# A three-stage transformer block on one core: a second buffer for a residual sum, element-wise steps moved between engines, and new instruction orders

### What is the reference?

```python
def reference(x, ctx, mask, ...):
    x = x + xattn(layernorm(x), ctx, mask)   # stage B: cross attention, 16 heads of 16, gated
    x = x + attn(layernorm(x))               # stage D: causal self attention over 32 rows
    x = x + ffn(layernorm(x))                # stage C: gated feed-forward, 256 -> 704 -> 256
    return x

def xattn(h, mem, mask):
    h = rmsnorm(h, norm_w)
    q, k, v = h @ wq.T, mem @ wk.T, mem @ wv.T
    a = softmax(where(mask, q k^T * scale, -inf)); a = nan_to_num(a, 0)
    return sigmoid(h @ wg.T) * ((a @ v) @ wo.T)

def attn(x):                                 # ternary weights, 16 query heads on 4 key heads
    q, k, v = split(x @ tern(w_qkv).T)
    q, k = rope(rms_norm(q)) * q_gain, rope(rms_norm(k))
    y = softmax(causal(q k^T / 4)) @ v
    return rms_norm(y) @ tern(w_proj).T

def act_quant(x):
    s = 127 / clip(max(abs(x)), 1e-5)
    return clip(round(x * s), -128, 127) / s

def ffn(x):                                  # act_quant ahead of each product, ternary weights
    h = silu(act_quant(x) @ w1q.T) * (act_quant(x) @ w3q.T)
    return act_quant(h) @ w2q.T
```

### What was edited?

- `x2` gets two buffers, chosen by the tile's parity; D_pj then waits for the output step two indices back instead of one.
- For the indices of the drain (`LATE` = 16 and above) ScalarE does what VectorE did: the rounding of the quantized input (D_xi), of the hidden activations (C_hb), the key masks (D_kT), and for index 16 the masking of the even heads (B_comb).
- For index 16 the subtraction of the maximum and the product with the reciprocal in the self attention's softmax (D_s3, D_p3) run on GpSimd.
- For all tiles the columns `zs`, `kap` (D_ks) and `osc` (C_osc) are made by GpSimd instead of VectorE; the semaphores are renumbered to suit.
- The key mask's row `mrow` is made by VectorE instead of GpSimd.
- The lists of steps are new on all five queues, some accumulator banks are others, and the numbers of fillers differ. Of the lists, only the parts around index 17 are shown (TensorE first, then VectorE).

```diff
@@ -48,6 +48,7 @@
 FF = 704
 FC = [(0, 256), (256, 256), (512, 192)]
 FH, END = 384, TILES + 2
+LATE = TILES
 FK = (FF + P - 1) // P
 LN_EPS, RMS_EPS, RMS_EPS_B = 1e-5, 1e-6, 1.1920929e-07
 NEG = 1.0e30
...
@@ -60,14 +61,14 @@
 
 
 BANK = {
-    "V1": (6,), "V2": (3,), "V3": (2,), "V4": (1,), "B_O": (0,), "B_oT": (2,), "B_wo": (0,), "B_xT": (5,),
+    "V1": (6,), "V2": (3,), "V3": (2,), "V4": (1,), "B_O": (0,), "B_oT": (5,), "B_wo": (5,), "B_xT": (5,),
     "B_qkv": (5,), "D_QT": (1,), "D_kT": (5,), "D_S": (0, 1), "D_PV": (3,), "D_yT": (6,), "D_pj": (6,), "C_xT": (2,),
     "C_z0": (6,), "C_z1": (2,), "C_z2": (6,), "C_hT": (2,), "C_y": (2,), "GATE": (6,), "Q_h": (2,), "Q_q": (4,),
     "PT00": (3,), "PT01": (4,), "PT10": (4,), "PT11": (1,), "PT20": (1,), "PT21": (3,), "PT30": (5,), "PT31": (6,),
-    "FS0": (5,), "TT0": (5,), "TT1": (6,), "TT2": (6,), "TT3": (5,), "FS1": (0,), "FS2": (2,), "B_st": (3,),
-    "S0": (3, 2, 0, 4), "S1": (2, 5, 3, 4), "S2": (5, 2, 1, 0), "S3": (3, 1, 4, 0), "P_h": (0,), "P_q": (1,),
-    "P_k0": (2,), "P_k1": (3,), "P_v": (4,), "P_vx": (5,), "K00": (5,), "K10": (1,), "K20": (5,), "K01": (1,),
-    "K11": (5,), "K21": (0,), "P_kx": (6,), "E_z2": (0,), "E_y": (3,), "E_hT": (1,),
+    "FS0": (0,), "TT0": (2,), "TT1": (6,), "TT2": (3,), "TT3": (2,), "FS1": (6,), "FS2": (2,), "B_st": (3,),
+    "S0": (3, 2, 0, 4), "S1": (5, 2, 3, 4), "S2": (5, 2, 1, 0), "S3": (3, 1, 4, 0), "P_h": (0,), "P_q": (1,),
+    "P_k0": (2,), "P_k1": (3,), "P_v": (4,), "P_vx": (5,), "K00": (6,), "K10": (1,), "K20": (5,), "K01": (5,),
+    "K11": (0,), "K21": (0,), "P_kx": (6,), "E_z2": (0,), "E_y": (3,), "E_hT": (1,),
 }
 
 
...
-            (16, "D_S"), (16, "C_xT"), (16, "B_oT"), (16, "C_z", 0), (16, "B_wo"), (16, "C_z", 1), (16, "C_z", 2),
-            (16, "B_xT"), (16, "B_qkv"), (16, "D_PV"), (16, "D_yT"), (16, "C_hT"), (16, "C_y"), (17, "D_QT"),
-            (17, "D_kT"), (16, "D_pj"), (17, "D_S"), (17, "C_xT"), (17, "C_z", 0), (17, "C_z", 1), (17, "C_z", 2),
-            (17, "D_PV"), (17, "D_yT"), (17, "C_hT"), (17, "C_y"), (17, "D_pj"), (18, "C_xT"), (18, "C_z", 0),
...
+            (16, "C_z", 2), (16, "B_xT"), (16, "B_qkv"), (16, "D_PV"), (16, "D_yT"), (16, "C_hT"), (16, "D_pj"),
+            (17, "D_kT"), (17, "D_QT"), (16, "C_y"), (17, "D_S"), (17, "C_xT"), (17, "C_z", 0), (17, "C_z", 1),
+            (17, "C_z", 2), (17, "D_PV"), (17, "D_yT"), (17, "D_pj"), (17, "C_hT"), (17, "C_y"), (18, "C_xT"),
...
-            (17, "C_q", 0), (17, "C_q", 1), (17, "C_q", 2), (17, "D_yT"), (17, "C_y"), (17, "D_pj"),
-            (17, "D_xstats"), (17, "D_xq", 0), (17, "D_xq", 1), (17, "D_xq", 2), (18, "C_z", 0), (18, "C_h", 0),
...
+            (17, "C_z", 2), (17, "C_h", 2), (17, "C_q", 0), (17, "C_q", 1), (17, "D_yT"), (17, "C_q", 2),
+            (17, "D_pj"), (17, "D_xstats"), (17, "D_xq", 0), (17, "D_xq", 1), (17, "C_y"), (17, "D_xq", 2),
...
-FIRST, LAST = 11, 11
+FIRST, LAST = 12, 12
...
 SPARE = {
-    (16, "B_oT", 0): 5, (16, "C_z", 2): 5, (16, "B_xT", 0): 8, (16, "B_qkv", 0): 11, (16, "D_PV", 0): 8,
-    (16, "D_yT", 0): 3, (16, "C_hT", 0): 17, (16, "C_y", 0): 10, (17, "C_xT", 0): 35, (17, "C_z", 0): 5,
-    (17, "C_z", 2): 9, (17, "D_yT", 0): 8, (17, "C_hT", 0): 21, (17, "C_y", 0): 10, (18, "C_xT", 0): 37,
-    (18, "C_z", 0): 5, (18, "C_hT", 0): 51, (18, "C_y", 0): 2,
+    (16, "D_kT"): 3, (16, "D_S"): 4, (16, "C_z", 2): 3, (16, "B_xT"): 8, (16, "B_qkv"): 11, (16, "D_PV"): 19,
+    (16, "D_yT"): 3, (16, "C_hT"): 12, (17, "D_kT"): 3, (17, "D_S"): 1, (17, "C_xT"): 19, (17, "C_z", 0): 12,
+    (17, "C_z", 2): 9, (17, "D_yT"): 8, (17, "D_pj"): 14, (17, "C_hT"): 4, (17, "C_y"): 10, (18, "C_xT"): 12,
+    (18, "C_z", 0): 5, (18, "C_hT"): 49, (18, "C_y"): 4,
 }
 OWN = {
-    (16, "B_O"): 16,
+
 }
 
 
...
@@ -751,7 +755,7 @@
         ys, ysq = prep[:, 16 * P:18 * P], prep[:, 18 * P:20 * P]
         yss, yv, yr = sb("yss", [P, 1]), sb("yv", [P, 1]), sb("yr", [P, 1])
         yT = [sb("yTh", [P, 2, P], F32R), sb("yTl", [P, 2, P], F32R)]
-        x2 = prep[:, 20 * P:22 * P]
+        x2 = [prep[:, n * P:(n + 2) * P] for n in (20, 26)]
 
         bs2, mv2, rv2, rs2 = sb("bs2", [P, 6]), sb("mv2", [P, 2]), sb("rv2", [P, 1]), sb("rs2", [P, 1])
         xf, xi = sb("xf", [P, D]), sb("xi", [P, D])
...
@@ -821,11 +825,10 @@
         B_pv, B_ys, B_yss, B_yv, B_yr = sig("B_pv"), sig("B_ys"), sig("B_yss"), sig("B_yv"), sig("B_yr")
         B_yTp, B_yTh, B_yTl, B_pp, B_x2 = sig("B_yTp"), sig("B_yTh"), sig("B_yTl"), sig("B_pp"), sig("B_x2")
 
-        C_st = sig("C_st", 10)
-        C_v, C_r, C_cl = sig("C_v"), sig("C_r"), sig("C_cl")
+        C_st, C_po, C_os = sig("C_st", 8), sig("C_po", 5), sig("C_os")
         C_xp, C_xT, C_zp, C_th, C_zu, C_h = sig("C_xp"), sig("C_xT"), sig("C_zp", 3), sig("C_th", 3), sig("C_zu", 3), sig("C_h", 3)
-        C_q = sig("C_q", 7)
-        E_q, E_p, E_T = sig("E_q"), sig("E_p"), sig("E_T")
+        C_q = sig("C_q", 6)
+        E_h, E_q, E_p, E_T = sig("E_h"), sig("E_q"), sig("E_p"), sig("E_T")
         C_hp, C_hT, C_yp, C_yo = sig("C_hp"), sig("C_hT"), sig("C_yp"), sig("C_yo")
 
 
...
@@ -1026,8 +1035,6 @@
 
             pool.wait_ge(L_tab, 16)
             q_root(0)
-            pool.wait_ge(L_mask, 16)
-            g.tensor_scalar(mrow[:, :], mask8[:, :], 1.0, -NEG, ALU.subtract, ALU.mult).then_inc(W_mb, 1)
             ct_lo(0, 0)
             ct_lo(0, 1)
             for b in range(BT):
...
@@ -1097,10 +1104,39 @@
                         root(i1 - 1, B_yss, i1, yss[:, :], yv[:, :], yr[:, :], 1.0 / D, RMS_EPS_B, B_yv, B_yr)
                     elif k == "D_xroot":
                         if due(i1 - 1):
-                            pool.wait_ge(C_st, 10 * i1 - 10)
-                        root(i1 - 1, C_st, (i1 - 1) * 10 + 2, mv2[:, 1:2], rv2[:, :], rs2[:, :], 1.0, LN_EPS, C_v, C_r)
-                        pool.wait_ge(C_r, i1)
-                        g.tensor_scalar(cl2[:, :], rv2[:, :], rs2[:, :], 1e-5 / 127.0, ALU.mult, ALU.mult).then_inc(C_cl, 1)
+                            pool.wait_ge(C_st, 8 * i1 - 11)
+                        pool.wait_ge(C_st, 8 * i1 - 6)
+                        g.tensor_scalar(rv2[:, :], mv2[:, 1:2], 1.0, LN_EPS, ALU.mult, ALU.add).then_inc(C_po, 1)
+                        pool.wait_ge(C_po, 5 * i1 - 4)
+                        g.tensor_tensor(rs2[:, :], rv2[:, :], halfneg[:, 0:1], ALU.pow).then_inc(C_po, 1)
+                        pool.wait_ge(C_po, 5 * i1 - 3)
+                        g.tensor_scalar(cl2[:, :], rv2[:, :], rs2[:, :], 1e-5 / 127.0, ALU.mult, ALU.mult).then_inc(C_po, 1)
+                    elif k == "D_ks":
+
+                        pool.wait_ge(C_st, 8 * i1 - 3)
+                        if due(3 * i1 - 3):
+                            pool.wait_ge(C_th, 3 * i1 - 3)
+                        pool.wait_ge(C_po, 5 * i1 - 3)
+                        g.tensor_scalar(zs[:, :], amc[:, :], rs2[:, :], fk[:, 0:1], ALU.mult, ALU.mult).then_inc(C_po, 1)
+                        pool.wait_ge(C_po, 5 * i1 - 1)
+                        if due(6 * i1 - 8):
+                            pool.wait_ge(C_q, 6 * i1 - 8)
+                        g.tensor_scalar(kap[:, :], zs[:, :], zs[:, :], fk[:, 3:4], ALU.mult, ALU.mult).then_inc(C_po, 1)
+                    elif k == "C_osc":
+
+                        pool.wait_ge(C_q, 6 * i1 - 10)
+                        if due(i1 - 2):
+                            pool.wait_ge(C_yo, i1 - 2)
+                        g.tensor_scalar(osc[:, :], hmc[:, :], fk[:, 2:3], 1.0, ALU.mult, ALU.mult).then_inc(C_os, 1)
+                    elif k == "D_s3":
+
+                        pool.wait_ge(B_mx, i1)
+                        g.tensor_tensor(sc2, sc2, mx2[:, :].unsqueeze(2).to_broadcast([P, BT * KV, S]),
+                                        ALU.subtract).then_inc(B_s3, 1)
+                    elif k == "D_p3":
+                        pool.wait_ge(B_rc2, i1)
+                        g.tensor_tensor(pr2, pr2, rd2[:, :].unsqueeze(2).to_broadcast([P, BT * KV, S]),
+                                        ALU.mult).then_inc(B_p3, 1)
 
             run("pool", body)
 
...
@@ -1271,6 +1307,29 @@
                             act.wait_ge(B_sp, i1 - 1)
                         copy(qTs.rearrange("p b s q -> p s b q"),
                              xb("D_QT")[:, 0:D].rearrange("p (s b q) -> p s b q", s=2, b=BT)).then_inc(B_qTs, 1)
+                    elif k == "B_comb":
+
+                        act.wait_ge(A_pv, 4 * i)
+                        act.wait_ge(B_op, i - 1)
+                        sc.activation(fl(oe), ops[:, :, 0:S], ACT.Copy, scale=tab[:, C_EVEN:C_EVEN + 1]).then_inc(B_oe, 1)
+                    elif k == "D_kT":
+                        act.wait_ge(B_kTp, i1)
+                        act.wait_ge(B_sp, i1 - 1)
+                        for j in range(2):
+                            last = sc.activation(kbd[:, :, j, :], xb("D_kT")[:, 0:P].rearrange("p (b k) -> p b k", b=BT), ACT.Copy,
```

(167 more changed lines are left out.)

726 lines of the change are left out of this document (333 added, 393 removed), and 118 rows, old and new, of the table SCHEDULE.

### What did one profiled run look like?

How to read it: one execution, slowest core, us unless ns; L and a number is a source line. 1 busy time by engine, 2 the same in 40 slices (tenths; PEclk the granted TensorE clock), 3 DMA queues, 4 the chain that set the end, 5 groups by cost and what they waited for, 6 DMA issues and landing times. The chain is left out here.

```text
span 521.4 us, 20574 instructions
## 1 busy us (share of the span) xinstructions
PE 509.7 (98%) x7233; PEld 426.8 (82%) x7233; DVE 434.5 (83%) x1411; ACT 413.5 (79%) x1148; POOL 298.2 (57%) x519
## 2 busy tenths in 40 slices
PE   7999999999999999999999999999999999999997
PEld 6788888787888888788888888787788888787776
DVE  2498686988989897989989897988979897999975
ACT  4899999887989797888979797986979888693322
POOL 3546766575582947566574848566484937352410
PEclk8999999999999999999999999999999999999999
DMA  7754223033323213133141413232523023000000
GB/s 232 240 184 131 76 64 106 14 96 93 116 54 67 92 37 112 42 75 105 59 119 57 122 54 98 87 78 54 132 66 94 23 77 75 23 13 25 24 13 10
DMA packets 42804, 42.20 MB, mean 81 GB/s; under 512 B 16080, under 2 KB 33488, under 8 KB 42704
## 3 DMA queue, kind: packets, MB, share of 16 engines
q1 hardware_dynamic: 42704, 40.90, 27.7%
HBM read 38.13 MB, written 2.75 MB: 78 GB/s over the span
## 5 line engine op out<-in xcount | busy, mean ns | idle before, releaser
L1224 ACT ACTIVATE pr<-sm,nb 128x257 f32<-128x257 f32 x256 | 129.5, 511 | 7.6 <-DVE nb L1469 4.7
L1469 DVE CUSTOM_DVE_ANT_0 sm<-x_ps,mbias 128x257 f32<-128x257 f32 x256 | 100.0, 419 | 21.7 <-PE x_ps L1814 19.7
L995 POOL TENSOR_TENSOR cTl<-cx,cTh 128x512 fp32r<-128x512 f32 x64 | 83.0, 1305 | 46.0 <-ACT cTh L1113 38.8
L1113 ACT ACTIVATE pt<-x_ps 128x512 f32<-128x512 f32 x112 | 63.9, 599 | 9.6 <-PE x_ps L1824 9.2
L1824 PE MATMUL x_ps<-tab,pr 128*128 128x128 f32 x512 | 70.0, 274 | 0.0
L1824 PEld LDWEIGHTS x_ps<-tab,pr 128*128 128x128 f32 x512 | 58.7, 141 | 5.4 <-issue 0.8
L1003 POOL TENSOR_TENSOR sr<-sv,halfneg 128x20 f32<-128x20 f32 x16 | 58.1, 3634 | 1.3
L1694 PE MATMUL x_ps<-wvTh,cTh 128*128 128x256 f32 x256 | 56.0, 300 | 0.2 <-issue 0.2
L1694 PE MATMUL x_ps<-wvTh,cTl 128*128 128x256 f32 x256 | 51.3, 282 | 0.0
L1694 PE MATMUL x_ps<-wvTl,cTh 128*128 128x256 f32 x256 | 51.3, 282 | 0.0
L1224 ACT ACTIVATION_READ_ACCUMULATOR pr<-sm,nb 128x1 f32 x256 | 50.9, 199 | 0.0
(11 more groups left out here) (212 smaller groups left out, 1266.5 us busy)
## 6 DMA issues: line engine op xcount, KB each, us to landing
cx<-in_ctx SPq DMA_DIRECT2D x64, 256.0 KB, 3.5
mbias<-mask_bias SPq DMA_DIRECT2D x64, 128.5 KB, 3.6
xq<-in_x SPq DMA_DIRECT2D x16, 128.0 KB, 3.3
xr<-in_x SPq DMA_DIRECT2D x16, 128.0 KB, 2.5
vx<-end_values SPq DMA_DIRECT2D x64, 32.0 KB, 2.4
wraw<-self_values SPq DMA_DIRECT2D x64, 32.0 KB, 2.0
out<-prep SPq DMA_DIRECT2D x16, 128.0 KB, 2.3
fraw<-in_L_ffn_w SPq DMA_DIRECT2D x2, 704.0 KB, 6.7
```

The costliest lines, as they stand in the source:

```text
L995: g.tensor_tensor(cT[1][:, :, b % BT, :], cx[:, b % BT, :, :], cT[0][:, :, b % BT, :].bitcast(F32), ALU.subtract).then_inc(A_ctl, 1)
L1113: return sc.activation(dst, src, ACT.Copy)
L1224: sc.activation(pr[:, b % 2, gr, :], sm[:, b % 2, gr, :], ACT.Exp, bias=nb[:, n:n + 1], scale=-1.0, accum_out=st[:, 0, b, gr:gr + 1]).then ...
L1469: v.tensor_tensor_reduce(out=sm[:, b % 2, gr, :], in0=xb(f"S{b}", gr)[:, 0:LK], in1=mbias[:, b, :], scale=1.0, scalar=0.1 * NEG, op0=ALU.a ...
```

### How fast was the old version?

| what | before |
|---|---|
| time, median of 3 | 522.09 us |
| profiled execution, its own time | 523.19 us |
| its span on the core | 521.4 us |
| granted TensorE clock, mean | 0.997 |
| TensorE busy | 509.7 us (98%) |
| VectorE busy | 434.5 us (83%) |
| ScalarE busy | 413.5 us (79%) |
| GpSimd busy | 298.2 us (57%) |

### What was predicted before the run?

The prediction took TensorE to bound the streaming of tiles and VectorE the drain. It summed 1 us for streaming, 3 for moved work and 2.5 for the projection: 6.5 off 522.1, about 515.5 us, range 509 to 521.

### What happened to the run time?

Run time went down by 0.52%.

The changed kernel took 519.73 us (median of 20, 517.69 to 521.96) where the kernel before took 522.2 us (median of 20 beside it): a ratio of 0.9948, 95% interval 0.993 to 0.9966. That is 2.7 us by the ratio; 6.6 us had been forecast. The profiled execution took 518.8 us, its span 517.0 us, at a mean granted clock of 0.997.

What follows compares the result with a forecast made beforehand.

Steps and rivals of the forecast that it cites:

- Faster: Whole kernel: the change makes it faster, chance 0.83, against 0.07 for the same and 0.10 for slower.
- 1 us in all, with the earlier mask row: While tiles stream: TensorE sets the pace, so the change wins at most its idle time, 1 us in all.
- The drain, 5.5 us forecast: Drain, paced by VectorE: 3 us from work moved off it and 2.5 us from the earlier last projection.
- The order of the last projection: Drain, last tile: projection goes ahead of its predecessor's second feed-forward product, saving about 2.5 us.
- the moves off VectorE: Drain: 6 to 7 us of VectorE time goes to ScalarE and GpSimd; half, 3 us, shortens the chain.
- The rival, new waits in TensorE's in-order list while tiles stream: Reordered streaming: 1 us of waits in each of 13 tiles outweighs the drain, about 528 us; slower had chance 0.10.

### Why the prediction had the way right and the size wrong

**The main cause.** The change gains about 4.5 us in the last 50 us and gives much of it back in the first 30. It puts, in ScalarE's list, the rounding of a context batch ahead of two key copies, and that batch's load goes out late: SyncE, as in the kernel before, waits for a store to land first, and then issues two other loads ahead of this one. ScalarE stands 3.48 us, TensorE 3.33 us behind it, and in the trace TensorE's clock is at the lower level right after that idle time. With nothing but that rounding moved behind the two key copies and three short steps after them, the kernel took 517.25 us where the changed one took 520.96 on the same chip; with nothing but the loads behind the store issued about 4 us sooner it took 515.75 us, 0.9851 of the time before.

**Faster: right, by way of the drain.** The measured ratio is 0.9948 (0.993 to 0.9966): the drain's gain is larger than the start's loss.

**The size, 6.6 us forecast and 2.7 measured: wrong in one term.** The step that failed is the first one, "1 us in all, with the earlier mask row" for everything ahead of the drain. The argument was that TensorE is full while tiles stream, so that a new order can only win its idle time. The start was not looked at by itself and so put at nothing, though new lists for five queues act there too. With the drain put back to the old lists and engines, the rest of the change took 1.0041 of the time before (1.0002 to 1.0081): where 1 us of gain was forecast stands a loss of about 2.1 us. With the rounding behind the key copies, and so without the start's wait, the whole change gives 0.9883 and 0.9885 of the time before, 6.1 and 6.0 us; the forecast sum of 6.5 would have stood.

**The drain, 5.5 us forecast: near.** Undoing it costs 4.2 to 4.9 us. The order of the last projection was put at 2.5 us, and with that projection alone put back the kernel took 1.0002 of the time before, 2.2 to 2.8 us more than the changed one, with VectorE idle 3.02 us for the projection. That the size fits so well is partly luck: the figure has in it a fall of TensorE's clock behind an idle time of 2.76 us, for which the forecast had no term. What is left for the moves off VectorE and the other new orders of the drain is about 2 us, where 3 had been said for the moves; the moves were not tried alone. ScalarE needs 792 ns for the rounding that VectorE did in 531, and VectorE waits 0.62 to 0.68 us for it in the places where nothing else is to be done.

**The rival, new waits in TensorE's in-order list while tiles stream: right in kind, wrong in place.** It was priced at 1 us a tile over 13 tiles, 528 us. No such loss shows: from tile 3 to tile 13 the changed kernel gains 4.1 us on the one before (about 3.6 for the same work). The wait came once, at the start, by way of ScalarE's list.

**What the streaming gain is.** Partly it is catching up. With the loads issued about 4 us sooner the kernel is 4.15 us ahead of the changed one at tile 3 (104.83 against 108.98) and 1.66 ahead at tile 13 (398.13 against 399.79): a lead of the start shrinks by 2.5 us while streaming. With the rounding behind the key copies the lead shrinks by 1.3 us, from 2.81 to 1.49. So 1.3 to 2.5 us of the 3.6 that the changed kernel wins on the one before are the late start's, and about 1 to 2.3 are the new order's own, near or above the 1 us that was forecast. These are single traces; which of the new orders gives it was not tried.
